# Causal attention of a two-layer network: output projection in three fp32r passes instead of two fp32 passes, and one key block later

### Which function is being tuned?

```python
def attention(x, wq, wk, wv, wo):
    b, s, _ = x.shape
    q = (x @ wq).reshape(b, s, H, HD)
    k = (x @ wk).reshape(b, s, KV, HD)
    v = (x @ wv).reshape(b, s, KV, HD)
    ...
    q = apply_rope(q, cos, sin)
    k = apply_rope(k, cos, sin)
    rep = H // KV
    k = jnp.repeat(k, rep, axis=2)
    v = jnp.repeat(v, rep, axis=2)
    scores = jnp.einsum('bqhd,bkhd->bhqk', q, k) / np.sqrt(HD)
    causal = jnp.tril(jnp.ones((s, s), dtype=bool))
    scores = jnp.where(causal[None, None], scores, jnp.finfo(scores.dtype).min)
    probs = jax.nn.softmax(scores, axis=-1)
    out = jnp.einsum('bhqk,bkhd->bqhd', probs, v).reshape(b, s, H * HD)
    return out @ wo
```

### What was edited?

The four fp32 matmuls of an out become twelve fp32r matmuls (high times high, high times low, low times high). ScalarE's copy to `ao` rounds to the high half, and VectorE subtracts it from PSUM to get the low half `ao_low` (one buffer). The weights `wo` are split once in a unit, the high half by ScalarE and the low half by GpSimd, during row 7. The out moves one key block later in rows of three blocks and more (from before value 1 to before value 2 of the next row). VectorE's subtraction stands at the second turn of the next row, or, where no turn comes in between, just before the out.

```diff
--- before.py
+++ after.py
@@ -2045,7 +2045,8 @@
         x, mod, ps, ident = g.x, g.mod, g.ps, g.ident
         SCALE = 1.0 / float(np.sqrt(HD))
         nrm, hs, nwb, w_s, cos, sin = g.nrm, pre.hs, pre.nwb, pre.w_s, pre.cos, pre.sin
-        wo_s = sb("wo", [P, 2, REP, D])
+        wo_s = sb("wo", [P, REP, D])
+        wo_r = [g.under_mod[:, 0, 0:REP * D].rearrange("p (h d) -> p h d", h=REP), sb("wolo", [P, REP, D], F32R)[:, :, :]]
         HI, LO = 0, 1
         ER = 4
         hT, wh = pre.hT, pre.wh
@@ -2054,7 +2055,7 @@
         THREE = ((HI, HI), (HI, LO), (LO, HI))
         e = sb("e", [P, 2, REP, L])
         side = sb("side", [P, REP, 5 * P])
-        ao = sb("ao", [P, 2, REP, P])
+        ao, ao_low = sb("ao", [P, 2, REP * P], F32R), g.under_mod[:, 1, 0:REP * P]
         mask = sb("mask", [P, L])
         product = pre.cos.rearrange("p (a d) -> p a d", a=4)
         summed = flat(side[:, :, :])[:, 0:TB * D].rearrange("p (a b) -> p a b", a=TB)
@@ -2062,7 +2063,7 @@
         d_x = nc.dram_tensor("a2_dx", [B * L, D], F32, kind="Internal").ap()
         names = ("own", "acc", "res", "xn", "tr", "hT", "hlow", "whigh", "wlow", "unit", "w", "rot", "sum", "high", "rope", "rope_k",
                  "v", "nb", "e", "rc", "en", "en_last", "xout", "xin", "spare", "wo_in",
-                 "tp", "eT", "o", "ao", "wo", "hs", "mask", "norm2")
+                 "tp", "eT", "o", "ao", "ao_low", "wo_high", "wo_low", "wo", "hs", "mask", "norm2")
         s = {n: sem(n) for n in names}
         block = ctx.enter_context(nc.Block())
         U = B * KV
@@ -2090,7 +2091,7 @@
             put = lambda *t: todo.append(t)
 
             def value(u, i, j):
-                if j == min(i, 1) and (u, i) != (0, TB - 1):
+                if j == min(i, 2) and (u, i) != (0, TB - 1):
                     put("out", u if i < TB - 1 else u - 1, (i + 1) % TB, 0)
                 put("value", u, i, j)
 
@@ -2198,10 +2199,10 @@
                 if u + 1 < U:
                     for dst, src in head_columns(pre, wq, wk, wv, (u + 1) % KV):
                         sp.dma_start(dst, src).then_inc(s["w"], 16)
-                if u >= 2:
-                    sp.wait_ge(s["wo"], outs[u - 2, 0] + 1)
+                if u >= 1:
+                    sp.wait_ge(s["wo_low"], u)
                 kv = u % KV
-                sp.dma_start(wo_s[:, u % 2, :, :], wo[kv * REP * P:(kv + 1) * REP * P, :].rearrange("(h p) d -> p h d", p=P)).then_inc(s["wo_in"], 16)
+                sp.dma_start(wo_s[:, :, :], wo[kv * REP * P:(kv + 1) * REP * P, :].rearrange("(h p) d -> p h d", p=P)).then_inc(s["wo_in"], 16)
                 if u == 0:
                     sp.wait_ge(s["res"], TB // 2)
                     sp.dma_start(d_x.rearrange("(j p) d -> p j d", p=P), x[:, :, :]).then_inc(s["xout"], 16)
@@ -2274,8 +2275,14 @@
                     c += [lambda q=q: early(2 * q, 2) for q in range(SCALED_AHEAD // 2)]
                 return c
 
-            late, extra = [], []
+            late, extra, sums = [], [], []
             dve.wait_ge(s["mask"], 2)
+
+            def sum_low(u, i):
+                r = rows[u, i]
+                dve.wait_ge(s["ao"], r + 1)
+                after(dve, s["wo"], r)
+                dve.tensor_tensor(ao_low, ps[:, 6 + r % 2, :], ao[:, r % 2, :].bitcast(F32), ALU.subtract).then_inc(s["ao_low"], 1)
 
             def normal(u, i, h):
                 q = i * REP + h
@@ -2302,6 +2309,10 @@
                     if (i, h) == (TB - 1, 0):
                         extra = chores(u)
                     since += 1
+                    if sums:
+                        sums[0][2] += 1
+                        if sums[0][2] > 0:
+                            sum_low(*sums.pop(0)[:2])
                     if late and since == 2:
                         normal(*late.pop(0))
                     elif late and since == 1 and h == i:
@@ -2311,6 +2322,10 @@
                 elif what == "value":
                     if late and (i, h) == (0, 0):
                         normal(*late.pop(0))
+                    if h == i:
+                        if sums:
+                            sum_low(*sums.pop(0)[:2])
+                        sums.append([u, i, 0])
                 elif what == "project":
                     n = unit[what, u, i, h]
                     a, b_ = rotated(u)
@@ -2336,6 +2351,8 @@
                     dve.tensor_tensor(hT[LO][:, i, :], pair(n), hT[HI][:, i, :].bitcast(F32), ALU.subtract).then_inc(s["hlow"], 1)
                 elif what == "out":
                     c = (u // KV) * TB + i
+                    if sums and sums[0][:2] == [u, i]:
+                        sum_low(*sums.pop(0)[:2])
                     if (u, i) == (KV, TB - 1):
                         dve.wait_ge(s["spare"], 1)
                     dve.wait_ge(s["wo"], outs[u, i] + 1)
@@ -2369,6 +2386,9 @@
                     q, c = i * REP + h, by_pool[scored[u, i, h]]
                     pool.wait_ge(s["rc"], c)
                     pool.tensor_tensor(probs(i, h), probs(i, h), rc[:, q:q + 1].to_broadcast([P, (i + 1) * P]), ALU.mult).then_inc(s["en"], 1)
+                elif what == "turn" and (i, h) == (TB - 1, 4):
+                    pool.wait_ge(s["wo_high"], u + 1)
+                    pool.tensor_tensor(wo_r[LO], wo_s[:, :, :], wo_r[HI].bitcast(F32), ALU.subtract).then_inc(s["wo_low"], 1)
                 elif what == "weights":
                     low_weights(u, i)
                 elif what == "project":
@@ -2415,6 +2435,11 @@
                     act.wait_ge(s["tp"], k + 1)
                     act.activation(eT[:, k % ER, :], ps[:, bank[what, u, i, h], :], ACT.Copy).then_inc(s["eT"], 1)
                     turns += 1
+                    if (i, h) == (TB - 1, 3):
+                        act.wait_ge(s["wo_in"], 16 * (u + 1))
+                        if u > 0:
+                            act.wait_ge(s["wo"], outs[u - 1, 0] + 1)
+                        act.activation(wo_r[HI], wo_s[:, :, :], ACT.Copy).then_inc(s["wo_high"], 1)
                     if turns in (10, 29):
                         act_root(act, g, 1, 1 + turns // 29)
                     if turns == (U - 3) * BLOCKS + 6:
@@ -2435,7 +2460,7 @@
                     act.wait_ge(s["o"], rows[u, i] + 1)
                     if rows[u, i] >= 2:
                         act.wait_ge(s["wo"], rows[u, i] - 1)
-                    act.activation(ao[:, rows[u, i] % 2, :, :].rearrange("p a b -> p (a b)"), ps[:, 6 + rows[u, i] % 2, :], ACT.Copy).then_inc(s["ao"], 1)
+                    act.activation(ao[:, rows[u, i] % 2, :], ps[:, 6 + rows[u, i] % 2, :], ACT.Copy).then_inc(s["ao"], 1)
                 if what == "project":
                     unhigh.append([u, i, 0])
                 elif what in ("turn", "score"):
@@ -2532,18 +2557,22 @@
                         if i == TB - 1:
                             pe.wait_ge(s["v"], valued[u - u % 2, 1])
                         if rows[u, i] > 1:
-                            pe.wait_ge(s["ao"], rows[u, i] - 1)
+                            pe.wait_ge(s["ao_low"], rows[u, i] - 1)
                     mm = pe.matmul(ps[:, 6 + rows[u, i] % 2, :], v[:, j, u % 2, :], eT[:, k % ER, :], start=(j == 0), stop=(j == i))
                     if j == i:
                         mm.then_inc(s["o"], 1)
                 elif what == "out":
                     pe.wait_ge(s["ao"], rows[u, i] + 1)
                     if i == TB - 1:
-                        pe.wait_ge(s["wo_in"], 16 * (u + 1))
+                        pe.wait_ge(s["wo_low"], u + 1)
                     ring_free(token)
-                    for h in range(REP):
-                        mm = pe.matmul(ps[:, bank[token], 0:D], ao[:, rows[u, i] % 2, h, :], wo_s[:, u % 2, h, :],
-                                       start=(h == 0), stop=(h == REP - 1))
+                    high = ao[:, rows[u, i] % 2, :]
+                    for x_, y_ in THREE:
+                        if x_ == LO:
+                            pe.wait_ge(s["ao_low"], rows[u, i] + 1)
+                        for h in range(REP):
+                            mm = pe.matmul(ps[:, bank[token], 0:D], (high, ao_low)[x_][:, h * P:(h + 1) * P], wo_r[y_][:, h, :],
+                                           start=(h == 0 and x_ == y_), stop=(h == REP - 1 and x_ == LO))
                     mm.then_inc(s["wo"], 1)
 
     g.norms += 3
@@ -2560,6 +2589,8 @@
     with ctx:
         with nc.sbuf_tensor("under_x", [P, NT * D], F32R) as under_x:
             g.under_x = under_x
+            with nc.sbuf_tensor("under_mod", [P, B, 6 * D], F32R) as under_mod:
+                g.under_mod = under_mod
         g.x = ctx.enter_context(nc.sbuf_tensor("x", [P, NT, D], F32))
         g.mod = ctx.enter_context(nc.sbuf_tensor("mod", [P, B, 6 * D], F32))
         g.ident = ctx.enter_context(nc.sbuf_tensor("ident", [P, P], F32))
```

### What does the profiler show before the change?

How to read it: one execution, slowest core, us unless ns; L and a number is a source line. 1 busy time by engine, 2 the same in 40 slices (tenths; PEclk the granted TensorE clock), 3 DMA queues, 4 the chain that set the end, 5 groups by cost and what they waited for, 6 DMA issues and landing times. The chain is left out here.

```text
span 2379.8 us, 36426 instructions
## 1 busy us (share of the span) xinstructions
PE 2225.6 (94%) x12746; PEld 1829.5 (77%) x12746; DVE 1598.2 (67%) x2948; ACT 1327.1 (56%) x2434; POOL 1144.6 (48%) x673
## 2 busy tenths in 40 slices
PE   7989999995999979999997989999999999977997
PEld 3369999983999978998886667777777777746886
DVE  6677888868877765545765765456555545647886
ACT  4476777734666645344434555646455564535775
POOL 0558999921333323343364455554545555403554
PEclk9899999997999999999999999999999999998999
DMA  4593371118622221000001000000000000027332
GB/s 138 218 377 99 94 305 63 62 63 281 196 37 37 38 64 37 1 1 1 1 1 58 25 1 21 23 3 21 1 25 1 21 4 15 27 94 231 50 53 41
DMA packets 109656, 168.46 MB, mean 71 GB/s; under 512 B 31266, under 2 KB 78498, under 8 KB 107428
## 3 DMA queue, kind: packets, MB, share of 16 engines
q1 hardware_dynamic: 94500, 145.35, 17.6%
q0 software_dynamic: 14976, 20.78, 5.3%
HBM read 118.57 MB, written 47.60 MB: 70 GB/s over the span
## 5 line engine op out<-in xcount | busy, mean ns | idle before, releaser
L706 POOL TENSOR_TENSOR mb_dbx<-mb_ud,mb_bb 128x1024 f32<-128x1024 f32 x128 | 302.8, 2371 | 75.0 <-DVE mb_h L554 35.1
L554 DVE TENSOR_TENSOR_SCAN mb_h<-ps,mb_dbx 128x1024 f32<-128x1024 f32 x128 | 292.2, 2289 | 57.6 <-ACT ps L667 45.7
L2416 ACT ACTIVATE a_eT<-ps 128x512 f32<-128x512 f32 x288 | 171.3, 595 | 241.0 <-PE ps L2526 239.2
L2295 DVE CUSTOM_DVE_ANT_0 ps<-ps,a_mask 128x1024 f32<-128x1024 f32 (+7 forms) x256 | 194.5, 761 | 165.1 <-PE ps L2515 164.1
L2536 PE MATMUL ps<-a_eT,a_v 128*128 128x512 f32 x576 | 297.1, 597 | 6.4 <-ACT a_eT L2416 6.3
L2371 POOL TENSOR_TENSOR a_e<-a_e,a_rc 128x1024 f32<-128x1024 f32 (+5 forms) x144 | 189.5, 1325 | 232.1 <-DVE a_rc L2284 231.6
L849 PE MATMUL ps<-mb_dg,mb_hts 128*128 128x128 f32 x2048 | 251.5, 276 | 4.6 <-DMA mb_dg<-mb_ddiag 4.2
L849 PEld LDWEIGHTS ps<-mb_dg,mb_hts 128*128 128x128 f32 x2048 | 240.1, 193 | 6.3 <-DMA mb_dg<-mb_ddiag 4.4
L2015 POOL TENSOR_TENSOR a_elo<-a_e,a_ehi 128x1024 fp32r<-128x1024 f32 x48 | 117.6, 2451 | 205.8 <-PE ps L1799 105.5
L2400 ACT ACTIVATE a_e<-ps,a_nb 128x1024 f32<-128x1024 f32 (+5 forms) x192 | 156.1, 813 | 70.4 <-DVE a_nb L2295 65.4
L676 ACT ACTIVATE mb_hts<-ps 128x512 f32<-128x512 f32 x256 | 139.1, 595 | 91.5 <-PE ps L834 91.5
(11 more groups left out here) (416 smaller groups left out, 5850.5 us busy)
## 6 DMA issues: line engine op xcount, KB each, us to landing
mb_bb<-mb_db_rows SPq DMA_DIRECT2D x16, 1024.0 KB, 9.9
mb_dg<-mb_ddiag SPq DMA_DIRECT2D x15, 1024.0 KB, 12.3
e_wg<-in_g SPq DMA_DIRECT2D x8, 688.0 KB, 9.8
e_wu<-in_u SPq DMA_DIRECT2D x8, 688.0 KB, 10.5
e_wd<-in_d SPq DMA_DIRECT2D x8, 640.0 KB, 10.2
mb_ddiag<-mb_dbx SPq DMA_DIRECT2D x8, 512.0 KB, 3.9
mb_xz<-mb_dxa SPq DMA_DIRECT2D x8, 512.0 KB, 3.6
e_rows<-raw SPq DMA_DIRECT2D x2, 2048.0 KB, 10.1
```

Source lines behind the costliest of these rows:

```text
L554: dve.tensor_tensor_scan(h[:, at % 2, :], pair(at % 2), dbx[:, at % 2, :], 0.0, ALU.mult, ALU.add).then_inc(s_h, 1)
L706: pool.tensor_tensor(dbx[:, at % 2, :], ud[:, kk % 2, 0, :], bb[:, n, :], ALU.mult).then_inc(s_dbx, 1)
L2295: dve.tensor_tensor_reduce(row_of(n, w), row_of(n, w), cut(mask[:, L - w:L], w), -SCALE, 3e38, ALU.add, ALU.min, nb[:, q:q + 1]).then_inc( ...
L2416: act.activation(eT[:, k % ER, :], ps[:, bank[what, u, i, h], :], ACT.Copy).then_inc(s["eT"], 1)
```

### What were the times without the change?

| what | value |
|---|---|
| time, median of 3 runs | 2384.89 us (2382.98 to 2387.8) |
| the profiled execution | 2381.56 us, span 2379.8 us |
| TensorE matmul busy | 2225.6 us, 94% of the span |
| VectorE busy | 1598.2 us, 67% |
| ScalarE busy | 1327.1 us, 56% |
| GpSimd busy | 1144.6 us, 48% |
| mean granted TensorE clock | 0.972 |
| causal attention | from about 1290 to about 2100 us of the span |
| out matmuls, L2545 | 512 passes of 256 columns, first at 1309.7 us, last at 2114.3 us |

### What happened to the run time?

Run time went up by 1.6%.

The changed kernel takes 2422.1 us (median of 4 runs, 2421.2 to 2426.4) against 2385.2 us before: a ratio of 1.016, 95% interval 1.0148 to 1.0173, or 37 us more. The forecast was 2408 us with a range of 2388 to 2424.

The account below looks back on a forecast made before the run. The prediction took TensorE to bound the causal attention, 99.58 of 100 us busy at full clock. Saving 18 us and adding waits of 33 and 8 us gave +23 us, so 2408 us, range 2388 to 2424.

Parts of the forecast that it names:

- The cheaper passes: In each of 64 attention outs, twelve fp32r passes take 1.44 us instead of 1.72 us, saving 18 us.
- The wait for the bank: The second turn of row 2 waits about 4.7 us for VectorE's addition to hs, in 7 units: 33 us.
- The low half of row 1: The out of row 1 waits about 1.2 us for VectorE's reduce and subtraction, 7 times: 8 us.
- The forecast's way to end faster: VectorE's gap ahead of the last projection's products closes, or TensorE is late enough there: about 2375 us; faster 0.09.

### Why was the prediction right in direction and main mechanism, and 14 us short?

**Main cause.** The change made the kernel slower because the out of row 4 now stands behind the last projection of the next unit in VectorE's instruction order. VectorE adds that out to hs only after the projection's three products (3.7 us), and these in turn wait about 4 us for GpSimd. Until then the out's PSUM bank, which the second turn of row 2 needs, is not free, and TensorE, which bounds this stage, stands still for 4.1 to 4.5 us in six of the 7 units that project ahead, and in the first, where a norm stands in VectorE's list as well, for 5.7 us. Behind each of these waits it then works for 3 to 5 us at half clock. With only that projection put behind the out, the waits for hs fell from 33.4 to 2.8 us and the kernel took 2382.5 us instead of 2422.1.

VectorE takes its list strictly in order, even if the next item has long been ready: the out was over at 1599.8 us, VectorE stood idle until 1602.0, and its addition came at 1605.7. The Trainium skill, "TensorE: Matmul & The Clock Gate", section "Architectural detail: the array is 16× 32×32, not 1× 128×128", says that VectorE and ScalarE work their queues in strict first-in, first-out order; the trace agrees, with those 5.9 us between the end of the out and its addition.

**The cheaper passes: right.** Twelve fp32r passes were put at 1.44 us an out against 1.72 for eight fp32 passes, 18 us in 64 outs. Measured are 1.41 us, 20 us. The saving is real but hidden. With that projection later, and the low half of row 1 made before the next unit's score is reduced, the kernel took 2375.5 us, 8 us under the kernel before; its waits in the attention are still 10 us longer (29.0 us against 19.2).

**The wait for the bank: right.** It was forecast at 4.7 us, 7 times, 33 us. The seven waits measured 30.7 us: 5.7 us in the first unit, 4.5 in the second and 4.1 in each of the other five. With three small ones that makes 33.4 us of waits for hs; 6.2 us of such waits were there before, 4.8 of them in the first unit, so 27 us are new. The forecast took its unit from the middle of the attention and did not see that the first unit waits already. One more wait of 4.0 us came up in the first unit, for ScalarE's copy to `eT`, which stands in ScalarE's list behind a step of the norm that waits for VectorE; the forecast did not have it either.

**The low half of row 1: right.** The last four passes of the out of row 1 need a low half that VectorE makes late; forecast at 1.2 us, 7 times, 8 us; measured 0.98 us, and 7.4 us with one of 0.50 in another place. VectorE reduces the next unit's last score first. Subtracting ahead of that reduction took 7.0 us off.

**The forecast's way to end faster** (VectorE's idle gap ahead of the products closes, or TensorE comes late enough) did not come about: the gap was 4.16 us after, 4.41 before, and in both traces it ends with a low half that GpSimd makes.

**The step that failed: the clock was left out.** The forecast counted a wait of TensorE as its length. Behind each of the seven waits TensorE was granted half its clock for 3.1 to 5.3 us of dense work. The waits of the attention rose by 41 us, and the passes saved 20; that makes 21, while 37 were measured. With the wait filled by matmuls whose results nobody uses, at the same place in the schedule, the clock stayed full behind six of the seven waits and the kernel took 2409.7 us, 12.4 us less (10.9 us, if each is taken against the kernel before that ran beside it; 14.7 us in the attention of the two traces). So 11 to 15 us of the difference are the half clock behind these seven waits.

The rest is in the first unit. It has three more stretches at half clock, behind waits of 2.19, 4.04 and 1.79 us; the first and the last are

```profile
1314.50:1318.00 3.50, 3.50 (x17) 3.40 (x16) 3.36 (x9) 2.51 (x5) 1.70 (x2) 0.51 0.00 0
1399.50:1403.50 4.00, 4.00 (x20) 3.87 (x19) 1.60 (x5) 2.75 (x5) 3.09 (x3) 0.57 0.02 6
```

An estimate from such windows (busy time times what is missing from full clock) gives 20.0 us in ten stretches of the attention after, and 1.5 us in one stretch before. Then 40.7 us of waits less 19.8 us of passes and plus 18.5 us of half clock make 39.4 us, and the attention of the two traces differs by 39.8 us (1297.68 to 2149.52 against 1297.31 to 2109.37). The waits ahead of these three stretches were not filled, so their price is an estimate and not shown by a run.

That the waits rose by just the forecast 41 us (33 and 8) is luck: 34.6 us are the two kinds that were forecast (27.2 for the bank, 7.4 for the low half), and the other 6 us are the 4.0 us wait of the first unit and longer waits for ScalarE's exponentials (8.8 us against 5.3), less 2 us of waits for copies to `eT`.

The "TensorE: Matmul & The Clock Gate" page of the Trainium skill, section "Part 1: The HAM clock gate", gives the array two levels, 1.2 GHz after idleness and 2.4 GHz when busy; this trace agrees, with a granted clock of 0.55 in the 5.9 us behind an idle time of 4.1 us, and 1.00 in the same stretch without the idle time.

**Would three passes have done better without the move?** No, although it is the move that puts the out of row 4 behind the last projection. With the outs put back one block, still in three passes, the kernel took 2452.2 us: the outs of rows 5 and 4 then wait 2.97 and 3.77 us for their low halves, which VectorE makes behind the products of other projections. Both places that were tried for the outs of rows 5 and 4 meet a projection, on one side or the other. The move with the old two fp32 passes was not run, so what it alone costs stays open. What counts is what stands between an out, its low half and its addition in VectorE's list.

### What carries over to other kernels?

When an instruction moves in a shared list, check every engine that follows that list: the matmuls may find a better place while their reader on VectorE lands behind a long job that waits for a third engine. Ask for each moved PSUM result who frees its bank, and what that engine has to finish first. Where TensorE is the bound, price a wait of some 4 us at its length plus about half of it again for the clock (1.5 to 2.6 us on 4.1 to 4.5 us here), and look at the granted clock in the windows right behind the wait before calling a balance complete.

### What did the runs show of the hardware?

A stop of TensorE of 4.1 to 5.7 us in otherwise dense work was followed by half clock in each of the seven units, for 3.1 to 5.3 us of its work. Waits of about 1 us, as those for the low half of row 1, were followed by none. Waits of 1.8 to 2.2 us went both ways: in the changed kernel half clock came behind the one of 2.19 us at 1313.9 and the one of 1.79 us at 1398.4, none behind the one of 1.78 us at 1361.7; in the kernel before none came behind one of 1.79 us at 1390.1.

The price differs from unit to unit for the same wait: between the turn that waited and the score that waits 0.52 us lie 11.6 to 12.7 us in six units, and 10.1 us with the wait filled, so 1.5 to 2.6 us. Filling the seven waits with useless matmuls saved 12.4 us.
